# Bfloat16 products without a reader, placed in TensorE's waits of a three-layer transformer kernel

## The diff under test

TensorE runs products of a bfloat16 identity with `neg` (128x512, bfloat16) into a PSUM bank whose content nobody reads at that time. They wait for nothing. `keep_busy` is called ahead of the turns of the fill and the drain of both latent phases, at their start and end; plain loops do the same in the expert phases and in the multi-query phase.

```diff
+BUSY_START, BUSY_BETWEEN, BUSY_LOAD, BUSY_SLOT = 10, 38, 42, 2
+BUSY_FILL = {"latent": 4, "latent_t": 13, "k": 4, "un_t": 11}
+BUSY_FIRST = {"un_t": 3, "max_t": 8}
+BUSY_VALUES = 7
+BUSY_DRAIN = {"out_t": 4, "wo": 4, "rank": 7, "gate_t": 4, "gate": 4}
+BUSY_TURN, BUSY_MQA, BUSY_QUERIES = 4, 58, 11
...
+            def keep_busy(bank, count):
+                for _ in range(count):
+                    pe.matmul(bank[:, :], T.ident_bf[:, :], T.neg[:, :, :], start=True, stop=True)
...
                 pe.wait_ge(T.made, 1)
+                keep_busy(st[0], BUSY_START)
                 pe.wait_ge(L.first, 3 * 16)
+            else:
+                keep_busy(st[0], BUSY_BETWEEN)
             for i in steps:
                 for s in range(SLOTS):
                     for kind, off in TURNS[s]:
                         if kind in ("max_t", "rank") and ok(i + VALUE_SLOTS[s][0]):
+                            if i == NB and kind == "rank":
+                                keep_busy(mxp[0], BUSY_VALUES)
                             value_products(i + VALUE_SLOTS[s][0], VALUE_SLOTS[s][1])
                         if ok(i + off):
+                            if i <= 0:
+                                keep_busy(st[0], BUSY_FILL.get(kind, 0) if i < -1 else BUSY_FIRST.get(kind, 0) if kind == "max_t" or i < 0 else 0)
+                            if i > NB:
+                                keep_busy(mxp[0], BUSY_DRAIN.get(kind, 0))
                             turn(kind, i + off)
                     if ok(i + 1):
+                        if i == -1 or (i == 0 and s < 2):
+                            keep_busy(st[0], BUSY_SLOT)
                         causal_bounds(i + 1, s)
                         plain_scores(i + 1, s)
                     off, v = SCORE_SLOTS[s]
                     if ok(i + off):
+                        if i >= NB - 1:
+                            keep_busy(mxp[0], BUSY_SLOT if v else BUSY_VALUES if i == NB - 1 else 0)
                         shifted_scores(i + off, v)
+            keep_busy(mxp[0], BUSY_LOAD)
...
             turn_input(0)                      # experts, first chunk
+            for _ in range(BUSY_TURN):
+                pe.matmul(hp[HC - 1][:, :], T.ident_bf[:, :], T.neg[:, :, :], start=True, stop=True)
...
                 block_out_tile(c, k)           # experts, last chunk
+            if phase == 0:
+                for _ in range(BUSY_MQA):
+                    pe.matmul(hp[0][:, :], T.ident_bf[:, :], T.neg[:, :, :], start=True, stop=True)
...
+                    if is_int(i) and i == -1 and j == 2:      # multi-query attention
+                        keep_busy(BUSY_QUERIES)
                     if j == 0 and ok(i + 1):
                         turn_input(i + 1)
+                        if is_int(i) and i == -1:
+                            keep_busy(BUSY_TURN)
```

More of the change, by code:

```diff
@@ L1644, in output, with keep_busy @@
                     ins.then_inc(S.turn["wo"], 1)
+            def keep_busy(count):
+                for _ in range(count):
+                    pe.matmul(sp_[1][1][:, :], T.ident_bf[:, :], T.neg[:, :, :], start=True, stop=True)
             def iteration(i, par):
```

## The computation

```python
x = x + 0.5 * ffn_ref(layernorm(x), ...)      # latent attention, then experts
x = x + attn_ref(layernorm(x), ...)           # multi-query attention
x = x + 0.5 * ffn_ref(layernorm(x), ...)
# ffn_ref
x = x + mla_attention(rmsnorm(x, norm1_w), Wq, Wdkv, Wuk, Wuv, Wo, ln_g, ln_b)   # 16 heads of 8, latent of 64, causal
x = x + moe(rmsnorm(x, norm2_w), gate_w, gate_b, W1, b1, W2, b2)                 # 4 experts, hidden 512, top 1
# attn_ref: layer norm, 8 query heads of 64 over one key and value head, softmax, Wo, layer norm
```

## The kernel as it stood

| | us |
|---|---|
| median of 3 runs (lowest, highest) | 1171.1 (1168.54, 1177.42) |
| the profiled execution's own time; its span | 1171.71; 1170.0 |
| TensorE busy; VectorE; ScalarE; GpSimd | 1024.7; 794.9; 682.2; 637.1 |
| first step and last fill instruction at the longer durations, first latent phase | 9.82; 57.8 |
| the same in the second latent phase | 740.16; 787.9 |
| drain of the first latent phase on TensorE, last plain scores to last `rank` | 295.2 to 330.2 |
| first chunk of experts, first transpose to the transposes of the second chunk | 340.39 to 350.34 |
| multi-query attention, first transpose to the second sequence's transpose | 440.63 to 450.03 |
| `neg` is made by GpSimd; first TensorE instruction | 4.26; 9.82 |

### Its profile

How to read it: one execution, slowest core, us unless ns; L and a number is a source line. 1 busy time by engine, 2 the same in 40 slices (tenths; PEclk the granted TensorE clock), 3 DMA queues, 4 the chain that set the end, 5 groups by cost and what they waited for, 6 DMA issues and landing times.

```text
span 1170.0 us, 27649 instructions
## 1 busy us (share of the span) xinstructions
PE 1024.7 (88%) x9036; PEld 725.4 (62%) x9096; DVE 794.9 (68%) x2362; ACT 682.2 (58%) x1893; POOL 637.1 (54%) x1206
## 2 busy tenths in 40 slices
PE   3899999998749957999999998489999999874995
PEld 2566767676537745777777776246666766653774
DVE  3578888887224436888888886367888888722443
ACT  4167767776512216888888887116777677651221
POOL 6378988886514551112212212537898888651455
PEclk9999999999759988999999999559999999975998
DMA  5334552342054622000000000131344334215461
GB/s 154 88 100 111 159 153 75 87 103 68 35 207 141 222 84 56 1 2 0 0 0 0 0 2 1 36 74 41 73 103 103 80 83 98 68 38 205 138 226 64
DMA packets 54152, 95.84 MB, mean 82 GB/s; under 512 B 5966, under 2 KB 38170, under 8 KB 54032
## 3 DMA queue, kind: packets, MB, share of 16 engines
q1 hardware_dynamic: 47120, 77.27, 24.4%
q0 software_dynamic: 6912, 17.06, 3.9%
HBM read 36.23 MB, written 25.03 MB: 52 GB/s over the span
## 4 chain that ended last, share of the span: by engine, by line
PE 67%; DVE 13%; issue 8%; ACT 5%; POOL 4%; DMA 2%; SPq 0%; ACTq 0%; DVEq 0%; POOLq 0%
PE mla_mxp L869 7%; PE moe_hp L1186 7%; PE moe_yp L1195 6%; PE mla_ov L891 6%; DVE mla_mx L666 5%; PE mqa_ptp L1601 5%; PE mla_mxp L857 5%; PE mqa_ov L1616 4%; PE mqa_s L1585 3%; PE mla_st L845 3%; PE mla_misc L782 3%; PE mqa_misc L1641 3%; ACT mqa_pr L1414 2%; PE mqa_q L1607 2%; PE mla_misc L786 2%
## 5 line engine op out<-in xcount | busy, mean ns | idle before, releaser
L666 DVE TENSOR_REDUCE mla_mx<-mla_mxp 128x2 f32<-128x512 f32 (+1 forms) x384 | 246.4, 682 | 51.2 <-PE mla_mxp L869 47.6
L505 ACT ACTIVATE mla_pr<-mla_st 128x512 f32<-128x512 f32 x384 | 208.2, 594 | 120.5 <-PE mla_st L845 120.0
L433 POOL TENSOR_SCALAR_AFFINE_SELECT mla_pr<-mla_pr 128x256 f32<-128x256 f32 (+1 forms) x384 | 180.0, 486 | 60.6 <-ACT mla_pr L505 54.7
L1414 ACT ACTIVATE mqa_pr<-mqa_s,mqa_nmax 128x256 f32<-128x256 f32 x256 | 118.1, 484 | 0.6
L869 PE MATMUL mla_mxp<-stack 60*128 60x256 f32 (+1 forms) x1024 | 112.2, 319 | 0.0
L857 PE MATMUL mla_mxp<-neg,ident_bf 128*128 128x256 bf16 (+1 forms) x324 | 90.0, 313 | 22.2 <-DVE mla_mx L666 18.2
L891 PE MATMUL mla_ov<-mla_pr,va 128*32 128x256 f32 (+1 forms) x2048 | 103.7, 346 | 6.3 <-POOL mla_pr L433 6.1
L869 PEld LDWEIGHTS mla_mxp<-stack 60*128 60x128 f32 x1024 | 75.5, 195 | 48.2 <-issue 38.6
L1122 DVE TENSOR_SCALAR moe_h<-moe_hp,moe_w 128x512 f32<-128x512 f32 x44 | 32.9, 748 | 104.8 <-PE moe_hp L1186 104.8
L1421 ACT ACTIVATE mqa_pt<-mqa_ptp 128x512 f32<-128x512 f32 x128 | 78.1, 610 | 36.8 <-PE mqa_ptp L1601 35.7
L845 PE MATMUL mla_st<-stack 62*128 62x256 f32 (+1 forms) x1024 | 92.7, 279 | 6.8 <-ACT mla_pr L505 6.8
(11 more groups left out here) (193 smaller groups left out, 2230.8 us busy)
## 6 DMA issues: line engine op xcount, KB each, us to landing
stack<-mla_parts SPq DMA_DIRECT2D x128, 256.0 KB, 4.5
moe_rows<-sorted_rows SPq DMA_DIRECT2D x20, 784.0 KB, 4.8
moe_w<-in_experts SPq DMA_DIRECT2D x22, 578.0 KB, 5.9
sorted_rows<-spare SPq DMA_DIRECT2D x8, 784.0 KB, 4.0
X<-middle SPq DMA_DIRECT2D x3, 512.0 KB, 6.2
moe_rows<-sorted_rows SPq DMA_DIRECT2D x2, 528.0 KB, 5.1
sorted_rows<-mla_rows,mla_pos POOLq DMA_INDIRECT x64, 2.7
middle<-moe_o,moe_ids POOLq DMA_INDIRECT x44, 3.6
```

Of the source, the lines that this page charges most:

```text
L433: ins = pool.affine_select(out=view, in_=view, compare_op=ALU.is_ge, fill=0.0, base=0, pattern=[[0, heads], [1, P]], channel_multiplier=-1)
L505: act.activation(pr[:, 2 * v + half, :], st[half][:, :], ACT.Exp, scale=MSCALE)\
L666: dve.tensor_reduce(mx[b % 2][:, t, half * HH + h:half * HH + h + heads], heads_of(mxp[half], v), AX.X, ALU.max, negate=True).then_inc(S.m ...
L1414: ins = act.activation(pr[:, h % PR4, t, :], sp_[p % 2][m][:, t * SEQ:(t + 1) * SEQ], ACT.Exp, bias=nmax[:, h, t:t + 1], accum_out=sums[:, ...
```

## Forecast, written ahead of the run

TensorE was taken as bound by waits on other engines and loads, running at half speed between them. Fills 20, drains 3 each, expert chunks 9 and multi-query 3 made 38 us, taken as 36: 1135 us, range 1120 to 1155.

## Measured

The edit saved 2.6% of the run time.

| | before | after |
|---|---|---|
| median (lowest, highest), us | 1174.23 (1168.54, 1177.42), 4 runs | 1143.93 (1142.12, 1145.16), 4 runs |
| span of the profiled execution, us | 1170.0 | 1141.5 |
| mean granted TensorE clock | 0.930 | 0.992 |
| TensorE busy, us | 1024.7 | 1091.4 |

The ratio is 0.9742, with a 95% interval of 0.9707 to 0.9776: 30.3 us faster by the medians, 28.5 us by the two profiled executions. VectorE, ScalarE and GpSimd have the same busy time as before to 1 us; TensorE is busy for 67 us more and finishes sooner.

What follows compares the result with a forecast made beforehand.

Steps and rivals of the forecast that it cites:

- Two latent fills: Latent fills, 48 us each at the slow clock: 12 us gained less 2 us of overlong fillers, 10 us each, 20 in all.
- the first two steps: Start of each latent fill: a chain through ScalarE and VectorE, giving about 2 us each.
- The third: Next step of the latent fill: 19 us of nearly full TensorE falls to about 13.5 us, bound by VectorE's maxima.
- The fourth: The rest of each latent fill, behind its 19 us step: gives 2.5 us.
- fillers that outlast their wait: Latent fills: 2 us lost per fill, as 38 and 11 fillers come to 10.5 us against 8.60 us.
- First expert chunk: Expert phases: TensorE alone, 10 us that should take 5.5 us; 4.5 us gained per phase, 9 us in all.
- Multi-query start: The multi-query fill, after 13.04 us idle: gives 3 us.
- Two drains: Drains: 3 us gained each of some 6 us excess, since part lies off the chain.
- The strongest way to the other side: Early fill steps: gaps keep the clock low, 32 fillers push each by 8 us; about 1200 us; slower by over 1%: 0.03.
- The prices of one filler: Any filler on TensorE: about 0.22 us at 2.4 GHz, about 0.43 us at 1.2 GHz, estimated from pairs of product times.

## Review

### Why the prediction was right, and where its sizes were off

Forecast were 1135 us in a range of 1120 to 1155, 36 us of gain (the parts came to 38); measured were 1143.9 us and 30.3 us of gain. Direction and range held, the sum was 6 us too large. The parts are compared below by start times in one profiled execution of each kernel, which differ by 28.5 us. The parts missed by more than the sum, and partly against each other.

**The main cause is TensorE's clock, as the prediction had it.** The products without a reader remove no wait. They keep TensorE busy through it, so that the real products behind it run at 2.4 GHz in place of 1.2. These are the first products of the first expert chunk, before and after:

```profile
342.33 5.46 PE L1186 MATMUL moe_hp<-moe_xT,moe_w 128*128 128x512 f32 x6 [0.82 <-issue]
...
333.25 2.81 PE L1211 MATMUL moe_hp<-moe_xT,moe_w 128*128 128x512 f32 x6
```

And 32 value products in the drain took 2.79 us before and 1.51 us after; the mean granted clock rose from 0.930 (which counts 48 us of the first fill, slow by their durations, as full) to 0.992. With as many fillers in the same places but 32 columns in place of 512, so that the waits stayed idle, the time was 1182.0 us, ratio 1.004 to before: none of the gain is left. With only the long filler runs at the start and between phases it was 1168.5 us: at the entry of the second latent phase four 128x256 products ran in 1.08 us, and 5 us later, past a wait of 2.70 us, TensorE was at half clock again.

**Two latent fills, forecast 10 us each, 20 in all; 11.4 by the traces (4.0 and 7.4).** This is the term that was mis-sized most. Step by step in the second fill, from one sequence's input transpose to the next one's: the first two steps were said to give 2 us each and gave 1.4 and 1.2, as most of them is a chain through ScalarE, VectorE and GpSimd that no TensorE clock shortens. The third was said to fall to 13.5 us, where VectorE's maxima would bound it, and fell from 19.33 to 14.54. The maxima did not bound it by themselves: VectorE was busy for 11.16 of the 14.54 us and waited for TensorE's scores in between, while TensorE ran 20 fillers; whether these held the scores up, no run shows. The fourth was said to give 2.5 us and gave 1.8. That is 9.2 us in place of 12, less 1.8 us of fillers that outlast their wait, which was forecast as 2: the input of the first transpose was ready at 726.8 us and TensorE, busy with fillers, came at 728.7.

The first fill gave 5.5 us less a start 1.5 us late, because its clock fell again from 53.8 to 64.0 us, worth 3.7 us against the second fill. Part of both is luck: with the same fillers in it the first fill kept its clock in the execution of the kernel that had fillers at the start, between the phases and in the fills alone, and its first transpose came at 10.3 us in place of 11.4. With 8 fillers fewer at the start and 9 fewer between the phases the kernel took 1142.96 us, ratio 0.9741 to before: at the start its first transpose came 1.7 us sooner, but GpSimd's clearing of buffers until 13.57 us held the transpose of the latent rows at 16.1 us in place of 16.7, so the late start cost no more than 0.6 us by then.

**First expert chunk, forecast 4.5 us per phase; 3.2 and 3.4.** "10 us that should take 5.5" halved the whole chunk. It takes 6.8 us at full clock, as its last part had run fast before the change too and four fillers stand in it.

**Multi-query start, forecast 3 us; 1.5.** The products did become twice as fast (two 128x256 products in 1.17 us before and 0.65 after), but VectorE waited 4.59 us for the load of the next tokens, whose statistics stand in its list ahead of the queries' lower parts, and TensorE's next products waited for those. Its timeline after the change:

```profile
433.30 0.49 DVE L1517 BATCH_NORM_STATS2 mqa_st<-X 128x6 f32<-128x128 f32 x2 [4.59 <-DMA X<-middle]
...
434.05 0.39 DVE L1542 TENSOR_TENSOR mqa_q_lo<-mqa_q,mqa_q_hi 128x256 fp32r<-128x256 f32 x1
```

VectorE got the tokens 4.4 us after the phase's first transpose in both traces (445.02 less 440.63 us before, 433.30 less 428.86 after), whatever TensorE's clock.

**Two drains, forecast 3 us each; 4.4 each.** From the sixteenth input transpose to the last `rank` the time fell from 79.3 to 74.9 us in both latent phases. Here more of the excess lay on the chain than was taken, and this hid part of what the fills fell short.

**The strongest way to the other side** was that gaps like one of 1.86 us in the fill keep the clock low, so that every filler costs 0.43 us and the kernel takes about 1200 us. It did not happen: in the first phase 21 fillers took 7.21 us, which is 12 of them at 0.43 us and the others at 0.216, and all later ones ran at the full clock. The prices of one filler, forecast as 0.22 and 0.43 us, came out, though two products in 0.60 and in 1.04 us do not give them by a division: each of these times also holds the rest of the last product, which takes 0.38 us by itself where one more adds 0.216. Where fillers are entered slow, they do cost: with no fillers in the drain, the 42 ahead of the experts took 11.17 us in place of 9.22.

What stays open: whether more fillers prevent the falls. With two more ahead of each of four waits in the fill's last step, both fills stayed fast and the clock fell elsewhere (0.83 of full in one window of 10 us ahead of each drain); the time, 1142.87 us, is that of the whole change within its interval. Open too is what decides when the clock falls or rises inside a fill.

### What to carry to other kernels

Where TensorE waits in a fill, a drain or between phases and the work behind the wait is bound by TensorE, products without a reader pay with the durations of what follows: compare the same product in the slow stretch and in the steady one, and count only what TensorE itself bounds, not the chain through other engines. Fill the waits inside the stretch too and not only the long one ahead of it, and size each run by the fast duration (0.216 us for 512 bfloat16 columns here): one that outlasts its wait by 1.8 us pushes real work by as much, and behind one that ended 2.9 us early the next products ran at half clock (1.11 us in place of 0.66).

### What the runs showed of the hardware that was not expected

The time at the lower clock differs between executions with the same TensorE instructions. Fills without fillers inside took 59.3 and 59.2 us from first to fifth transpose (before), 63.6 and 64.7 (with all other fillers), and 65.0 and 58.2 (with only the long runs between phases); with short fillers inside 65.8 and 64.7; with full-length fillers 53.7, 50.0, 50.7, 50.0, 54.8, 50.1, 51.0 and 50.2 us. Each pair is from one profiled execution. So a single profile of before can mis-size a fill by 6 us. Before took 1167.9 to 1179.8 us in 37 runs and after 1142.1 to 1145.2 us in 4, but with 8 and 9 fillers fewer the time was 1139.1 to 1151.1 us in 6 runs: that the fillers narrow the spread is not shown. The Trainium skill, page "TensorE: Matmul & The Clock Gate", Part 1, says that the number of slow matmuls at the start of one kernel varies between runs. These traces agree: with the same fillers at the start, 12 of them were slow after the change and 7 in the kernel with fillers at the start, between the phases and in the fills alone. In the middle of a kernel it differs too: without fillers the fill of the second latent phase took 59.2 us before and 64.7 us in the kernel that kept all fillers but those of the fills and their starts.

TensorE stayed slow here while it was mostly busy. This view of before by windows of 5 us has its second fill (granted clock behind the five engines):

```profile
760.00:765.00 5.00, 4.21 (x17) 1.96 (x15) 2.87 (x6) 0.89 (x2) 2.40 (x4) 0.50 0.11 22
765.00:770.00 5.00, 4.67 (x19) 3.25 (x18) 2.91 (x10) 0.97 (x3) 2.04 (x5) 0.50 0.82 191
770.00:775.00 5.00, 4.12 (x18) 2.37 (x19) 3.14 (x8) 1.07 (x3) 2.87 (x6) 0.50 0.00 0
775.00:780.00 5.00, 4.10 (x18) 2.23 (x16) 2.91 (x6) 0.00 (x0) 0.73 (x1) 0.50 0.00 0
```

It was busy for 17.1 of 20 us there and the granted clock stayed at 0.50; up to 779.1 us its longest idle gap was 0.79 us, and there one of 1.47 us began. And the clock fell where the longest wait of the 10 us ahead was under 1 us (0.66 us ahead of the fall in the first fill after the change, 0.98 us in each window at 0.83 with more fillers in the fill's last step).
